# Attention: row sums taken by the exponentials, their turned reciprocals multiplied onto the heads' outputs, and the next sequence normalised on POOL

### What is the reference?

```python
def _L0_attn_ref(x, qkv_w, qkv_b, out_w, out_b):
    h, hd = (H, d // H)                       # 16 heads of 16
    scale = 1.0 / np.sqrt(hd).astype(np.float32)
    qkv = (x @ qkv_w + qkv_b).reshape(b, s, 3, h, hd)
    q, k, v = (qkv[:, :, 0], qkv[:, :, 1], qkv[:, :, 2])
    logits = jnp.einsum('bqhd,bkhd->bhqk', q, k)
    causal_mask = jnp.triu(jnp.ones((s, s), bool), 1)
    logits = jnp.where(causal_mask, -jnp.inf, logits) * scale
    att = jax.nn.softmax(logits, axis=-1)
    out = jnp.einsum('bhqk,bkhd->bqhd', att, v).reshape(b, s, d)
    return out @ out_w + out_b
...
h = jnp.concatenate([h, txt], axis=1)
h = h + _L0_attn_ref(_layernorm(h, axis=-1), L0_attn_qkv_w, L0_attn_qkv_b, L0_attn_out_w, L0_attn_out_b)
...
```

### What was edited?

The exponentials keep each row's sum as they go (an accumulator output on each of the 16 ACT instructions of a sequence). The values lose their column of ones and are laid out with 16 zeros between neighbouring heads, so that two products into the same 32 partitions, added up in PSUM, give both heads' outputs in the order that the projection reads. DVE takes the reciprocal of the sums, spread to 16 equal columns for each head; PE turns these 256 columns, ACT copies them, and DVE multiplies them onto the heads' outputs as it reads them from PSUM. The two turns of the outputs on PE (transposes of four blocks and of two) and the two copies on ACT (452 and 226 columns) are gone; in their place are the transposes of two blocks and one copy of 226 columns. The rows of the next sequence are normalised by POOL instead of DVE, and POOL's loop is written out.

```diff
--- before.py
+++ after.py
@@ -184,13 +184,14 @@
         xT = pl.take((KT, S))
         qkT = pl.take((2 * KT, S))
         negmax = pl.take((HEADS,), S)
-        vh = [pl.take((HEADS, 32), S) for _ in range(2)]
+        vh = [pl.take((HEADS // 2, 3, HD), S) for _ in range(2)]
+        vh_rows = [half.rearrange("p m t e -> p m (t e)") for half in vh]
         probs = pl.take((QUADS, 4, S), S)
         probsT = pl.take((QUADS, 4, S), S)
-        attn = pl.take((QUADS, S))
-        rsum = pl.take((HEADS, 1), S)
-        attn_n = pl.take((D,), S)
-        attn_nT = pl.take((KT, S))
+        expsum = pl.take((HEADS,), S)
+        rsum = pl.take((HEADS, HD), S)
+        rsumT = pl.take((KT, S))
+        attn = pl.take((KT, S))
 
         sh_w = sb("sh_w", [P, EW])
         xn2_all = sb("xn2", [P, B, D])
...
@@ -477,11 +477,17 @@
                 pool.tensor_tensor(resid[:, b, :], resid[:, b, :], o_b, ALU.add).then_inc(bias_added, 1)
                 pool.wait_ge(bias_added, b + 1)
 
+            def normalise(b):
+                pool.wait_ge(xnT_ps, b)
+                pool.tensor_scalar(xn, resid[:, b, :], mean[:, bass.ds(b, 1)], rstd[:, bass.ds(b, 1)], ALU.subtract, ALU.mult).then_inc(xn_ready, 1)
+
             pool.wait_ge(attn_in, ATTN_LOADS * 16)
             pool.wait_ge(pool_set, 6)
-            with pool.Fori(0, B) as b:
+            for b in range(B):
                 spread_keys(b)
                 add_bias(b)
+                if b < B - 1:
+                    normalise(b + 1)
 
         def pool_ffn(pool):
             pool.sem_inc(hid_odd, 2)
@@ -551,7 +557,7 @@
             pool.memset(round_at[:, 1:2], -ROUND).then_inc(pool_set, 1)
             pool.memset(ones2[:, :], 1.0).then_inc(pool_set, 1)
             for half in vh:
-                pool.memset(half, 1.0).then_inc(pool_set, 1)
+                pool.memset(half, 0.0).then_inc(pool_set, 1)
 
             pool_attention(pool)
 
@@ -603,34 +609,29 @@
                 act.wait_ge(negmax_ready, QUADS * b + r + 1)
                 for j in range(4):
                     h = 4 * r + j
-                    last = act.activation(probs[:, r, j], ps[0:S, 3 + r, j * S:(j + 1) * S], ACT.Exp, scale=-1.0, bias=negmax[:, h:h + 1])
+                    last = act.activation(probs[:, r, j], ps[0:S, 3 + r, j * S:(j + 1) * S], ACT.Exp, scale=-1.0, bias=negmax[:, h:h + 1],
+                                          accum_out=expsum[:, h:h + 1])
                 last.then_inc(probs_ready, 1)
 
             def turn_probs(b, r):
                 act.wait_ge(probsT_ps, QUADS * b + r + 1)
                 act.activation(probsT[:, r], ps[0:S, 3 + r, 0:4 * S].rearrange("p (j s) -> p j s", j=4), ACT.Copy).then_inc(turned_act, 1)
 
-            def outputs(b):
-                act.wait_ge(av_ps, b + 1)
-                act.activation(attn, ps[:, 7, 0:QUADS * S].rearrange("p (r s) -> p r s", r=QUADS), ACT.Copy).then_inc(attn_copied, 1)
-
-            def turn_back(b):
-                act.wait_ge(attn_nT_ps, b + 1)
-                act.activation(attn_nT, ps[:, 2, 0:KT * S].rearrange("p (k s) -> p k s", k=KT), ACT.Copy).then_inc(attn_nT_ready, 1)
-
-            def step(b, back=True, more=True):
+            def sums(b):
+                act.wait_ge(rsumT_ps, b + 1)
+                act.activation(rsumT, ps[:, 7, D:D + KT * S].rearrange("p (k s) -> p k s", k=KT), ACT.Copy).then_inc(rsumT_ready, 1)
+
+            def step(b, more=True, back=True):
                 exps(b, 0)
                 if more:
                     turn_x(b + 1)
                 exps(b, 1)
                 if back:
-                    outputs(b - 1)
+                    sums(b - 1)
                 for r in range(2, QUADS):
                     exps(b, r)
                 for r in (2, 3):
                     turn_probs(b, r)
-                if back:
-                    turn_back(b - 1)
 
             act.wait_ge(attn_in, ATTN_LOADS * 16)
             turn_x(0)
@@ -638,11 +639,10 @@
             with act.Fori(0, B - 2) as i:
                 step(i + 1)
             step(B - 1, more=False)
-            outputs(B - 1)
+            sums(B - 1)
             act_rstd(act, 1, BUT_ONE_SEQS, load=False)
             for b in range(BEFORE_BACK):
                 turn_row(act, b)
-            turn_back(B - 1)
 
         def act_tokens(act):
             for pair in range(B // 2):
@@ -951,9 +951,7 @@
             dve.wait_ge(stats_done, B)
 
         def dve_attention(dve):
-            def normalise(b, first=False):
-                if not first:
-                    dve.wait_ge(xnT_ps, b)
+            def normalise(b):
                 dve.tensor_scalar(xn, resid[:, b, :], mean[:, bass.ds(b, 1)], rstd[:, bass.ds(b, 1)], ALU.subtract, ALU.mult).then_inc(xn_ready, 1)
 
             def queries_keys(b):
@@ -963,8 +961,8 @@
 
             def values(b, par):
                 dve.wait_ge(v_ps, b + 1)
-                dve.tensor_tensor(vh[par][:, :, 0:HD], ps[0:S, 0, 0:D].rearrange("p (h e) -> p h e", h=HEADS),
-                                  v_b.rearrange("p (h e) -> p h e", h=HEADS), ALU.add).then_inc(v_ready, 1)
+                dve.tensor_tensor(vh[par][:, :, 0:3:2, :], ps[0:S, 0, 0:D].rearrange("p (m t e) -> p m t e", t=2, e=HD),
+                                  v_b.rearrange("p (m t e) -> p m t e", t=2, e=HD), ALU.add).then_inc(v_ready, 1)
 
             def maxima(b):
 
@@ -980,14 +978,15 @@
                 dve.wait_ge(probsT_ps, QUADS * b + r + 1)
                 dve.tensor_copy(probsT[:, r], ps[0:S, 3 + r, 0:4 * S].rearrange("p (j s) -> p j s", j=4)).then_inc(turned_dve, 1)
 
+            def sums(b):
+                dve.wait_ge(probs_ready, QUADS * (b + 1))
+                dve.wait_ge(rsumT_ps, b)
+                dve.reciprocal(rsum, expsum.unsqueeze(2).broadcast_to([S, HEADS, HD])).then_inc(rsum_ready, 1)
+
             def weigh(b):
-
-                dve.wait_ge(attnT_ps, b + 1)
-                heads = ps[0:S, 2, :].rearrange("p (h e) -> p h e", h=HEADS)
-                dve.reciprocal(rsum, heads[:, :, HD:HD + 1]).then_inc(rsum_ready, 1)
-                dve.wait_ge(rsum_ready, b + 1)
-                dve.tensor_tensor(attn_n.rearrange("p (h e) -> p h e", h=HEADS), heads[:, :, 0:HD],
-                                  rsum.broadcast_to([S, HEADS, HD]), ALU.mult).then_inc(attn_ready, 1)
+                dve.wait_ge(av_ps, b + 1)
+                dve.wait_ge(rsumT_ready, b + 1)
+                dve.tensor_tensor(attn, ps[:, 7, 0:KT * S].rearrange("p (k s) -> p k s", k=KT), rsumT, ALU.mult).then_inc(attn_ready, 1)
 
             def add_resid(b):
                 dve.wait_ge(oproj_ps, b + 1)
@@ -997,8 +996,8 @@
                 dve.bn_stats(stats[:, b, :], resid[:, b, :]).then_inc(stats_done, 1)
 
             def step(b, par, first=False, last=False, answer=True):
-                if not last:
-                    normalise(b + 1)
+                if not first:
+                    sums(b - 1)
                 maxima(b)
                 if answer:
                     add_resid(b - 2)
@@ -1012,7 +1011,7 @@
                     values(b + 1, 1 - par)
 
             dve.wait_ge(attn_in, ATTN_LOADS * 16)
-            normalise(0, first=True)
+            normalise(0)
             queries_keys(0)
             values(0, 0)
             step(0, 0, first=True, answer=False)
@@ -1505,53 +1505,47 @@
                 pe.wait_ge(v_ready, b + 1)
                 pe.wait_ge(turned_dve, 2 * b + 2)
                 pe.wait_ge(turned_act, 2 * b + 2)
-                for r in range(QUADS):
-                    for j in range(4):
-                        c = slice(32 * j, 32 * j + 32)
-                        last = pe.matmul(ps[c, 7, r * S:(r + 1) * S], vh[par][:, 4 * r + j, :], probsT[:, r, j, :],
-                                         start=True, stop=True, tile_position=(0, 32 * j), skip_group_check=True)
+                for k in range(KT):
+                    for t in range(2):
+                        for c in range(4):
+                            h = 8 * k + 2 * c + t
+                            last = pe.matmul(ps[32 * c:32 * c + 32, 7, k * S:(k + 1) * S], vh_rows[par][:, h // 2, HD * t:HD * t + 32],
+                                             probsT[:, h // 4, h % 4, :], start=t == 0, stop=t == 1, tile_position=(0, 32 * c),
+                                             skip_group_check=True)
                 last.then_inc(av_ps, 1)
 
-            def turn_heads(b, first=False):
-                pe.wait_ge(attn_copied, b + 1)
+            def turn_sums(b):
+                pe.wait_ge(rsum_ready, b + 1)
+                flat = rsum.rearrange("p h e -> p (h e)")
+                for k in range(KT):
+                    last = pe.transpose(ps[:, 7, D + k * S:D + (k + 1) * S], flat[:, k * P:(k + 1) * P], ident[0:S, 0:S])
+                last.then_inc(rsumT_ps, 1)
+
+            def project(b, first=False):
+                pe.wait_ge(attn_ready, b + 1)
                 if not first:
```

(37 more changed lines are left out.)

### What did one profiled run look like?

How to read it: one execution, slowest core, us unless ns; L and a number is a source line. 1 busy time by engine, 2 the same in 40 slices (tenths; PEclk the granted TensorE clock), 3 DMA queues, 4 the chain that set the end, 5 groups by cost and what they waited for, 6 DMA issues and landing times. The chain is left out here.

```text
span 743.2 us, 12680 instructions
## 1 busy us (share of the span) xinstructions
PE 662.8 (89%) x4153; PEld 482.3 (65%) x4153; DVE 508.4 (68%) x1319; ACT 370.8 (50%) x839; POOL 295.4 (40%) x249
## 2 busy tenths in 40 slices
PE   7799999998999998999996689899899985888785
PEld 5578888886566698999994556566566562444343
DVE  0678888887551225444215779999999999975986
ACT  0366676775311112222212666866866864724774
POOL 0011111110016103211211059889888886850526
PEclk9999999999999999999998899999999998998999
DMA  9900000000316137678624202202202202000003
GB/s 255 348 9 1 0 0 0 0 1 26 104 52 215 31 89 283 209 237 273 219 105 115 100 2 101 100 2 101 100 0 101 100 1 100 1 0 1 0 2 99
DMA packets 21007, 64.80 MB, mean 87 GB/s; under 512 B 4287, under 2 KB 12643, under 8 KB 16995
## 3 DMA queue, kind: packets, MB, share of 16 engines
q1 hardware_dynamic: 18851, 58.48, 23.3%
q0 software_dynamic: 2112, 5.77, 2.5%
HBM read 57.53 MB, written 6.70 MB: 86 GB/s over the span
## 5 line engine op out<-in xcount | busy, mean ns | idle before, releaser
L1368 DVE TENSOR_TENSOR_SCAN arena<-ps,arena 128x452 f32<-128x452 f32 x128 | 133.7, 1087 | 7.0 <-ACT ps L833 2.2
L531 POOL TENSOR_TENSOR arena<-arena 128x904 f32<-128x904 f32 x64 | 124.5, 1946 | 32.9 <-DVE arena L1368 28.6
L833 ACT ACTIVATE ps<-arena,sh_w 128x448 f32<-128x448 f32 x128 | 78.9, 631 | 57.5 <-DVE arena L1368 57.2
L1694 PE MATMUL ps<-work,arena 128*128 128x128 f32 x704 | 82.7, 276 | 2.5 <-DMA arena<-in_ex_w 2.5
L606 ACT ACTIVATE work<-ps,work 113x113 f32<-113x113 f32 x256 | 68.4, 395 | 31.0 <-DVE work L975 31.0
L1694 PEld LDWEIGHTS ps<-work,arena 128*128 128x128 f32 x704 | 80.9, 192 | 3.3 <-ACT work L680 2.8
L1358 DVE TENSOR_TENSOR arena<-arena,ps 128x904 f32<-128x904 f32 x64 | 69.0, 1079 | 10.2 <-PE ps L1867 10.1
L975 DVE CUSTOM_DVE_ANT_0 ps<-ps,const 113x113 f32<-113x113 f32 x256 | 60.5, 315 | 14.4 <-PE ps L1493 14.4
L470 POOL TENSOR_TENSOR xT<-work 128x452 f32<-128x452 f32 x16 | 15.1, 942 | 136.1 <-DVE work L961 136.1
L577 POOL DMA_INDIRECT answers_e<-work,slot_token x22 | 21.5, 979 | 116.3 <-DVE work L1145 116.0
L1885 PE MATMUL ps<-arena,const 128*128 128x452 f32 x96 | 43.5, 576 | 13.0 <-POOL arena L531 13.0
(11 more groups left out here) (269 smaller groups left out, 1350.0 us busy)
## 6 DMA issues: line engine op xcount, KB each, us to landing
arena<-in_ex_w SPq DMA_DIRECT2D x22, 1024.0 KB, 5.4
arena<-c_rows SPq DMA_DIRECT2D x8, 1808.0 KB, 6.5
arena<-in_ex_w SPq DMA_DIRECT2D x8, 512.0 KB, 7.6
rows_in<-xn SPq DMA_DIRECT2D x4, 448.0 KB
xn<-answers_e SPq DMA_DIRECT2D x4, 448.0 KB
out<-resid SPq DMA_DIRECT2D x8, 224.0 KB
arena<-in_patches SPq DMA_DIRECT2D x3, 576.0 KB, 6.1
sh_w<-in_sh_w SPq DMA_DIRECT2D x1, 1536.0 KB, 12.0
```

The costliest lines, as they stand in the source:

```text
L531: pool.tensor_tensor(read[kp], state[kp], c_all[par][:, 2 * c:2 * c + 2, :].unsqueeze(2).broadcast_to([P, 2, KT, N]), ALU.mult)\
L833: act.activation(decay_ps(n)[:, :, 1:], delta[par].rearrange("p k (b s) -> p (k b) s", b=GB)[:, :, 1:], ACT.Exp, scale=a_neg[:, 2 * c + n: ...
L1368: dve.tensor_tensor_scan(state[kp][:, n].rearrange("p k s -> p (k s)"), decay_ps(n).rearrange("p q s -> p (q s)"), drive[kp][:, n].rearran ...
L1694: last = pe.matmul(ps[:, bank, m * ETILE:(m + 1) * ETILE], held, xgT[par][:, k, :], start=k == 0, stop=k == KT - 1, skip_group_check=True)
```

### How fast was the old version?

| | before |
|---|---|
| time, median of 3 runs | 745.44 us (745.21 to 750.64) |
| the profiled execution's own time | 745.19 us |
| its span | 743.2 us |
| PE, DVE busy over the span | 662.8 us (89%), 508.4 us (68%) |
| ACT, POOL busy over the span | 370.8 us (50%), 295.4 us (40%) |
| busy from 110 to 120 us (attention): PE, DVE, ACT, POOL | 9.95, 8.77, 7.07, 1.67 us of 10 |
| granted TensorE clock from 110 to 120 us | 1.00 |
| one step of the attention (start of L957 at 115.20 us to its next at 124.14 us) | 8.94 us |

### What was predicted before the run?

The prediction took each attention step to be bound by a loop through ACT: about 0.4 us less, against 1.0 us for accumulators, net 0.6 us in 15 steps, 9 us, half a microsecond back in the tail: 754 us, range 744 to 770.

### Faster or slower?

The edit cost 1.6% of the run time.

| | before | after |
|---|---|---|
| time, median | 747.83 us (745.21 to 750.64, 4 runs beside the changed kernel) | 758.97 us (757.19 to 763.99, 4 runs) |
| ratio to before, 95% interval | | 1.0159 [1.0087, 1.0231] |
| the profiled execution's own time, its span | 745.19, 743.2 us | 760.64, 758.6 us |
| one step of the attention | 8.94 us | 9.53 us |
| from the values of the first sequence (33.8 and 33.4 us) to those of the last (168.5 and 177.7 us) | 134.7 us | 144.3 us |

The change makes the kernel slower by 1.6%, 11 us by the medians. In the profiled executions the attention takes 9.6 us more and the stretch behind it, up to the router, 2.8 us more.

What follows compares the result with a forecast made beforehand.

Steps and rivals of the forecast that it cites:

- The loop runs through ACT: Attention step: held by a loop through ACT, idle only once for DVE (about 1.6 us) and once for PE (0.51 us).
- The accumulator's price: Every exponential on ACT: an estimated 85 ns exposed for the accumulator; twelve on the loop make 1.0 us a step.
- The four of the first quad: First quad's exponentials on ACT: their accumulator reads hide in the idle time before the copy of the turned rows.
- The half microsecond credited to the removed turn of the outputs: PE before the last quad: without the outputs' turn (0.60 us), about 0.5 us of its 0.65 us delay comes back.
- the smaller copy on ACT: ACT in each step: copying 226 columns (0.36 us) instead of 452 (0.57 us) saves 0.21 us.
- The two new transposes: PE ahead of the next rows' turn: they lengthen ACT's 0.51 us idle time by about 0.3 us.
- The sum of a step: Attention step: all terms together give net about 0.6 us more in each of 15 steps, 9 us.
- The case of an accumulator that costs nothing: Attention step: with a nearly free accumulator, it gains some 0.15 to 0.4 us; at its strongest 739 us in total.
- DVE and POOL do not set the step: Attention step: DVE, POOL and PE's total work do not set it, so normalising on POOL buys nothing by itself.
- The tail: Stretch behind the attention loop: half a microsecond comes back there.

### Why the total was right and some of its terms were not

**The main cause.** Reading the accumulator behind every one of the 256 exponentials makes the kernel slower: 0.085 us of ACT each. With the accumulator alone put into the old kernel it is 1.45% slower (interval 0.7 to 2.2%), and with it taken out of the changed kernel, a constant standing in for the sums, nothing is left of the loss (ratio 1.000, 0.997 to 1.003). The changed kernel is 1.6% slower than before, at 758.97 us; 754 us, between 744 and 770 us, was forecast.

In each step every bank's probabilities are turned by PE and copied out by ACT (or DVE) before new scores may enter the bank. The step can be cut at four events that every timeline shows (us):

| | before | before with the accumulator | changed | changed without the accumulator |
|---|---|---|---|---|
| end of the last copy of probabilities to the copy of the turned rows | 3.41 | 3.40 | 3.60 | 3.60 |
| from there to the end of the last exponential | 3.74 | 4.84 | 4.64 | 3.57 |
| to PE's turn of the last quad | 0.65 | 0.06 | 0.06 | 0.41 |
| to the end of its copy on ACT | 1.14 | 1.23 | 1.23 | 1.15 |
| one step | 8.94 | 9.53 | 9.53 | 8.73 |

**"The loop runs through ACT": right for the changed kernel, only in part for the old one.** The prediction let the step run through ACT's exponentials of all four quads, and had ACT idle once for DVE and once for PE, 0.51 us before it copies the turned rows. PE's delay of 0.65 us before the last quad was a term of its sum, but not the wait that it gives ACT. There is this third wait, and it shows what held the old kernel between the row copy and the last quad:

```profile
110.56 2.04 PE L1475 MATMUL ps<-work 128*128 128x113 f32 x16
112.43 0.56 PE L1501 MATMUL ps<-const,work 113*113 113x113 f32 x4
112.83 0.60 PE L1520 MATMUL ps<-const,work 128*113 128x128 f32 x4
113.27 0.56 PE L1501 MATMUL ps<-const,work 113*113 113x113 f32 x4
113.66 1.03 PE L1481 MATMUL ps<-work 128*113 128x256 f32 x4
114.53 0.56 PE L1501 MATMUL ps<-const,work 113*113 113x113 f32 x4
...
115.12 0.55 ACT L611 ACTIVATE work<-ps 113x452 f32<-113x452 f32 x1 [0.71 <-PE ps L1501]
```

PE worked there without a gap in its fixed order, while the last exponentials had ended at 113.88 us. So the old loop went through PE, 4.39 us from the row copy to the turn of the last quad (3.74 + 0.65), and ACT's exponentials had about 0.65 us to spare. In the changed kernel it is PE that stands idle:

```profile
118.94 0.65 PE L1501 MATMUL ps<-const,work 113*113 113x113 f32 x4 [0.50 <-ACT work L612]
```

The same stretch is now 4.70 us (4.64 + 0.06), and the exponentials set it. Only what they add beyond the time to spare reaches the step.

**The accumulator's price: right in size, with some luck.** It was put at 85 ns for each exponential. No row of ACT stood behind that figure, only DVE's read of 142 ns beside it. ACT's exponentials came every 0.33 us where it had been 0.245 us, 0.085 us more. On the twelve behind the row copy this is 1.0 us as forecast; the second row of the table has 1.10 and 1.07 us, for the last read also has to end. The four of the first quad hid, as forecast: with the accumulator in the old kernel, the time up to the row copy stayed (3.41 and 3.40 us). The Trainium skill, "ScalarE: Activation LUTs", section "What ACT_TABLE_LOAD costs", says that an ACTIVATE with its bias in a pointer operand takes about 280 ns + 0.833 ns for each column, and that two in a row overlap by about 93 ns. For 113 columns that would be, as an estimate from that page, 374 ns and one every 281 ns. In the old kernel one lasted 392 ns and they came every 245 ns, so the overlap was nearly 150 ns; the measurement decides.

**The half microsecond credited to the removed turn of the outputs: near in size, wrong in cause.** With that turn gone, about 0.5 us was to come back of the 0.65 us by which PE had been late for the last quad. That delay did shrink by 0.59 us, but it shrank by just as much in the old kernel with the accumulator and with the turn still in place. The slower exponentials arrive after PE has caught up, whatever PE did before. So the step that failed is this term. Next to the accumulator the removed turn gave nothing that shows: from the row copy to the last turn it is 4.90 us with it (old kernel with the accumulator) and 4.70 us without it, and those 0.20 us are the smaller copy on ACT. Without the accumulator the same stretch fell from 4.39 to 3.98 us, 0.41 us, about the 0.44 us that the turn had taken in PE's order (112.83 to 113.27 us); no run removes it alone.

**The two new transposes: mis-sized a little.** They were put at 0.3 us ahead of the row copy and cost 0.19 us (3.41 to 3.60 us). The smaller copy on ACT was put at 0.21 us less and gave 0.20 us (4.84 to 4.64 us). These two cancel, which is why the old kernel with the accumulator and the changed kernel have the same step. Without the accumulator it is 0.19 us more ahead of the row copy and 0.41 us less behind it: the 0.21 us a step that the rest of the change gains.

**The sum of a step: 0.59 us where 0.6 was forecast.** It is +0.19 for the transposes, -0.20 for the smaller copy, +1.10 for the accumulator, -0.59 for PE's delay, and 0.09 us, not forecast, by which the last turn and its copy take longer (1.14 to 1.23 us). That these land on the forecast is partly luck, and so is the total. In the profiled executions 7.4 us come from 13 steps; the first two add 2.0 us whose cause is open, and the stretch behind the loop adds 2.8 us where half a microsecond less was forecast. The case of an accumulator that costs nothing was forecast at 0.15 to 0.4 us less a step and at best 739 us. Without the accumulator the step gained 0.21 us, but the kernel took 746.56 us beside 747.3 us for the old one, and 744.59 us with the narrow reciprocal too.

**"DVE and POOL do not set the step": it held, but by a small margin that was not foreseen.** The reciprocal spread over 256 columns took 1.74 us. The first row minimum began only as it ended, and so came 0.24 us later than with a reciprocal of 16 columns and a copy (0.24 and 0.29 us). With that narrow form the step stayed at 9.54 us, because ACT then waited 0.33 us for PE's turn of the next rows. By these numbers the wide form fits in with an estimated 0.1 us to spare. The normalisation took 1.22 us on POOL and 0.41 us on DVE, and no run isolates it; with the accumulator and the wide reciprocal taken out of the changed kernel, and the normalisation still on POOL, the step was 8.73 us against 8.94 us before.

**The tail was forecast 0.5 us shorter and became longer.** From the last values to the last normalised row it is 21.8 us before and 24.6 us after. It is 23.2 us in the changed kernel without the accumulator, 23.3 us with the narrow reciprocal, and 20.6 us with both, below the old kernel's. The accumulator alone makes the old kernel's 21.8 us into 23.4 us. So accumulator and wide reciprocal are the loss here, by one trace of each kernel; the rest of the change does shorten this stretch. The granted clock may have a part in it. In the last step PE waits for each quad's exponentials, and its clock falls. Busy time by stretch of the changed kernel (us; then PE, its weight loads, DVE, ACT and POOL, the granted clock, DMA share and GB/s):

```profile
181.00:184.00 3.00, 2.16 (x42) 1.59 (x30) 2.96 (x24) 3.00 (x20) 0.00 (x0) 1.00 0.00 0
184.00:186.50 2.50, 0.87 (x7) 0.51 (x5) 1.59 (x4) 2.50 (x17) 0.00 (x0) 0.97 0.00 0
186.50:190.00 3.50, 3.50 (x32) 2.60 (x36) 0.61 (x2) 0.94 (x2) 0.00 (x0) 0.53 0.00 0
```

PE was busy 0.87 of 2.5 us at a granted clock of 0.97; then the mean over 186.5 to 190 us was 0.53, close to the lower level of 1.2 GHz, and the output projection that stands there took 1.92 us where it takes 1.12 us. How much of the 2.8 us this is stays open. The changed kernel without the accumulator, too, has a fallen clock behind its loop (0.66 from 180 to 185 us), and the old kernel with the accumulator is 1.6 us slower there with its clock at 1.00 from 165 to 205 us.

### What carries over to other kernels?

Before a row sum is moved into ACT's accumulator, count how many short activations will carry it and whether they lie on the loop: here 256 reads of 0.085 us cost 1.5%, while the values' column of ones had given the sums along with products that were made anyway. Where two engines race to one point in a step, work out both paths and take the later one. A wait that shrinks because the other path got longer is not a gain from work removed elsewhere; the lengthening alone, put into the old kernel, tells the two apart. Take a reciprocal on the few distinct numbers and spread it by a copy: inside the loop that gave nothing here, behind it 1.3 us.

### What did the runs show of the hardware?

- ACT's accumulator output is an instruction of its own, ACTIVATION_READ_ACCUMULATOR, of 192 to 311 ns (median 238). Most of it runs beside its neighbours: 0.085 us of it shows between two exponentials of 113 columns (0.33 us from one to the next with it, 0.245 us without).
- DVE's reciprocal is slow by the column: 0.24 us for 16 columns and 1.74 us for 256, both from SBUF, (1.74 - 0.24) us / 240 or about 6.2 ns a column, while a copy to 256 columns took 0.29 us in all. The Trainium skill, "VectorE: DVE Perf Modes", section "First, the fixed hardware budget", has the reciprocal run as an iterative division with a repeat count of 8. A cost per column several times the copy's fits with that; no run here shows the count.
- One and the same normalisation of 113x256 took 1.22 us on POOL and 0.41 us on DVE.
